# Another block order in two scratch tensors, the query activation without GpSimd, and background jobs six pairs later

## The edit

Three things change together. In hS and wS the order of the two outer dimensions is exchanged: the blocks that one store writes were 4 MB apart and are now 1 MB apart, as in aS. In query pairs the bias plus one is added where the products are joined on VectorE (and where ScalarE copies the first one), the exponential takes a bias of -1, and the last step is the larger of min(exp(q), 1) and q + 1; GpSimd's pass is gone. Job k runs beside pair k + 6 rather than pair k: its load is issued in pair k + 6, its signs and first sums fall in pair k + 7, and its last sum and its store in pair k + 8.

```diff
+J0 = 6
...
-    hS = ext("hS", [14, 4, 128, 8 * 512], "Internal", BF16)
-    wS = ext("wS", [7, 4, 128, 8 * 1024], "Internal", FP8)
+    hS = ext("hS", [4, 14, 128, 8 * 512], "Internal", BF16)
+    wS = ext("wS", [4, 7, 128, 8 * 1024], "Internal", FP8)
...
+            def join(g, k, c, bank):
+                if g >= NQ:
+                    return e.tensor_tensor(c, bank[:, :], c, ALU.add)
+                f = g + NQ if k in (1, 2) else g
+                return e.scalar_tensor_tensor(c, bank[:, :], bq1[:, f:f + 1], c,
+                                              ALU.add, ALU.add)
...
-                e.tensor_tensor(c_u3, PC[:, :], c_u3, ALU.add).then_inc(c22_s, 1)
+                join(g, 1, c_u3, PC).then_inc(c22_s, 1)
...
             def sq(g, k):
                 q = 4 * g + k
-                e.wait_ge(r_s, q + 1)
+                e.wait_ge(e_s, q + 1)
                 if q >= 3:
                     e.wait_ge(pm_s, 2 * (q - 3) + 2)
                 e.scalar_tensor_tensor(sq_t[q % 3], e_q, 1.0, CQ[k],
-                                       ALU.min, ALU.add).then_inc(sq_s, 1)
+                                       ALU.min, ALU.max).then_inc(sq_s, 1)
...
-                e.copy(c_11, PA[:, :]).then_inc(c11_s, 1)
+                e.activation(c_11, PA[:, :], AF.Identity, bias=bq1[:, g:g + 1]).then_inc(c11_s, 1)
...
-                e.activation(e_q, CQ[k], AF.Exp, bias=bq_t[:, f:f + 1]).then_inc(e_s, 1)
+                e.activation(e_q, CQ[k], AF.Exp, bias=cneg1[:]).then_inc(e_s, 1)
...
-                if 1 <= g <= NJ:
-                    sign_job(g - 1)
+                if J0 + 1 <= g <= J0 + NJ:
+                    sign_job(g - 1 - J0)
...
-            def rect(g, k):
-                q = 4 * g + k
-                f = g + NQ if k in (1, 2) else g
-                e.wait_ge(e_s, q + 1)
-                e.tensor_scalar(CQ[k], CQ[k], bq_t[:, f:f + 1], 0.0,
-                                ALU.add, ALU.max).then_inc(r_s, 1)
...
-                if 1 <= g <= NQ:
-                    rect(g - 1, 3)
-                if 2 <= g <= NJ + 1:
-                    job_sum(g - 2, 3)
-                if g < NQ:
-                    rect(g, 0)
-                    rect(g, 1)
-                if g < NJ:
-                    load_job(g)
-                if 1 <= g <= NJ:
-                    job_sum(g - 1, 0)
-                if g < NQ:
-                    rect(g, 2)
-                if 1 <= g <= NJ:
-                    job_sum(g - 1, 1)
-                    job_sum(g - 1, 2)
+                if J0 + 2 <= g <= J0 + NJ + 1:
+                    job_sum(g - 2 - J0, 3)
+                if J0 <= g < J0 + NJ:
+                    load_job(g - J0)
+                if J0 + 1 <= g <= J0 + NJ:
+                    job_sum(g - 1 - J0, 0)
+                    job_sum(g - 1 - J0, 1)
+                    job_sum(g - 1 - J0, 2)
...
-                    dst = hS[b0:b0 + nb, i // 8, :, i % 8 * 512:(i % 8 + 1) * 512]
+                    dst = hS[i // 8, b0:b0 + nb, :, i % 8 * 512:(i % 8 + 1) * 512]
...
-                dst = wS[:, k // 8, :, k % 8 * 1024:(k % 8 + 1) * 1024]
+                dst = wS[k // 8, :, :, k % 8 * 1024:(k % 8 + 1) * 1024]
...
-                if 2 <= g <= NJ + 1:
-                    job_store(g - 2)
+                if J0 + 2 <= g <= J0 + NJ + 1:
+                    job_store(g - 2 - J0)
...
-                src = hS[HBLK[PROD2[pi]] * 2 + tq, kt, :, :]
+                src = hS[kt, HBLK[PROD2[pi]] * 2 + tq, :, :]
```

More of the change, by code:

```diff
@@ L91, in build @@
         bq_t = sb("bq_tb", [128, H], F32)
+        bq1 = bq_t
+        cneg1 = sb("cneg1", [128, 1], F32)
         usc = sb("uscb", [128, HC], F32)
@@ L220, in build @@
         e_s = sem("e_s")
-        r_s = sem("r_s")
+        bq1_s = sem("bq1_s")
         sq_s = sem("sq_s")
@@ L302, in kv_sum @@
                 if st == 0:
-                    e.wait_ge(ones_s, 3)
+                    e.wait_ge(ones_s, 4)
                 for kh in range(KVH):
@@ L536, in vector_program @@
             e.memset(ceps6[:], 1e-6).then_inc(ones_s, 1)
+            e.memset(cneg1[:], -1.0).then_inc(ones_s, 1)
             ln_stats(0)
@@ L551, in vector_program @@
                     e.wait_ge(smalls_in, 16 * 5)
+                    e.tensor_scalar(bq1[:], bq_t[:], 1.0, None, ALU.add).then_inc(bq1_s, 1)
                 if st >= 2:
@@ L626, in c21 @@
                 e.wait_ge(u3_s, g + 1)
-                e.tensor_tensor(c_s1, PB[:, :], c_s1, ALU.add).then_inc(c21_s, 1)
+                join(g, 2, c_s1, PB).then_inc(c21_s, 1)
             def c12(g):
@@ L631, in c12 @@
                 e.wait_ge(u2_s, g + 1)
-                e.tensor_tensor(c_u2, PC[:, :], c_u2, ALU.add).then_inc(c12_s, 1)
+                join(g, 3, c_u2, PC).then_inc(c12_s, 1)
             def sq(g, k):
                 q = 4 * g + k
-                e.wait_ge(r_s, q + 1)
+                e.wait_ge(e_s, q + 1)
                 if q >= 3:
@@ L844, in copy_c11 @@
                 e.wait_ge(p_s["p2"], g + 1)
-                if g >= 1:
+                if g == 0:
+                    e.wait_ge(bq1_s, 1)
+                else:
                     e.wait_ge(sq_s, 4 * (g - 1) + 1)
-                e.copy(c_11, PA[:, :]).then_inc(c11_s, 1)
+                e.activation(c_11, PA[:, :], AF.Identity, bias=bq1[:, g:g + 1]).then_inc(c11_s, 1)
             def exp_q(g, k):
@@ L1173, in wd_load @@
                     e.wait_ge(mm2_s, 8 * group(1, pi - 1, 0))
-                e.dma_start(wd[i % 8], wS[WBLK[PROD2[pi]], kt, :, :]).then_inc(wd_in[i % 8], 16)
+                e.dma_start(wd[i % 8], wS[kt, WBLK[PROD2[pi]], :, :]).then_inc(wd_in[i % 8], 16)
             def s_store(n):
```

## What the kernel has to compute

```python
xn = _layernorm(x)
q = xn @ Wq.T + bq;  k = xn @ Wk.T + bk;  v = xn @ Wv.T + bv     # 16 heads of q, 4 of k and v
sq = elu(q) + 1;  sk = elu(k) + 1
kv = einsum('bhsd,bhse->bhde', sk, v)
norm = einsum('bhsd,bhd->bhs', sq, sk.sum(axis=2))
attn = einsum('bhsd,bhde->bhse', sq, kv) / (norm[..., None] + 1e-6)
s = attn @ Wo.T
hidden = relu((xn @ sign(up_weight).T) * up_scale)               # 8192 wide
out = (hidden @ sign(down_weight).T) * down_scale * output_scale
y = x + s * silu(out)
```

## Baseline

| what | value |
|---|---|
| median of 3 runs | 3091.45 us (3074.09 to 3096.53) |
| the profiled execution's own time | 3089.94 us |
| its span on the slowest core | 3088.4 us |
| a query pair, by the issues of the aS stores (557.18, 605.44, 653.48 us) | 48 us |
| an up pair with a job, by the issues of the hS stores (908.80, 953.25, 997.90 us) | 45 us |
| first hS store issued, last up pair's last product ended | 690.11 us, 2000.3 us |
| first matmul of the output projection | 2105.84 us |
| TensorE busy in 700 to 1800 us, granted clock | 635.70 of 1100 us, 0.79 |
| TensorE busy in 2300 to 3088 us, granted clock | 754.40 of 788 us, 0.98 |
| DMA engines' busy share, 290 to 700 us and 700 to 1800 us | 0.52 and 1.05 |

### Profiler output for the unedited kernel

How to read it: one execution, slowest core, us unless ns; L and a number is a source line. 1 busy time by engine, 2 the same in 40 slices (tenths; PEclk the granted TensorE clock), 3 DMA queues, 4 the chain that set the end, 5 groups by cost and what they waited for, 6 DMA issues and landing times.

```text
span 3088.4 us, 29650 instructions; the slowest of 8 cores (3005.4 to 3088.4 us)
## 1 busy us (share of the span) xinstructions
PE 2355.5 (76%) x10880; PEld 1053.5 (34%) x10880; DVE 1083.5 (35%) x1425; ACT 699.3 (23%) x691; POOL 575.3 (19%) x527
## 2 busy tenths in 40 slices
PE   5999877775565565466456568919999999999997
PEld 2555322222222222222122223404444444444443
DVE  4787555552222122222122223314510221014244
ACT  2332444452232233223223222200001000001011
POOL 0000545542221221222122110000000110002122
PEclk8999988887887787788777789959999999999998
DMA  7333446569999999999999999895372563336653
GB/s 186 135 125 81 81 98 104 101 108 123 92 114 113 101 105 117 101 108 111 108 98 112 113 90 87 93 151 122 119 243 102 176 186 109 112 137 190 206 158 116
DMA packets 168589, 381.03 MB, mean 123 GB/s; under 512 B 11136, under 2 KB 119680, under 8 KB 151680
## 3 DMA queue, kind: packets, MB, share of 16 engines
q1 hardware_dynamic: 130080, 247.48, 47.9%
q0 software_dynamic: 37648, 131.10, 24.6%
q10 hardware_dynamic: 720, 0.57, 0.1%
HBM read 339.26 MB, written 127.93 MB: 151 GB/s over the span
## 4 chain that ended last, share of the span: by engine, by line
PE 40%; DMA 39%; DVE 8%; issue 4%; POOL 3%; ACT 3%; another core or an unknown queue 3%; DVEq 0%; SPq 0%; ACTq 0%; POOLq 0%
DMA hS<-r 34%; PE psA L472 7%; PE psB L472 7%; PE psC L472 6%; PE psM L472 4%; PE ps_k L325 4%; PE ps_v L335 3%; PE psN L472 3%; PE psB L411 2%; ACT r L896 2%; POOL r L987 2%; DVE r L639 2%; DMA y<-r 2%; PE psA L411 1%
## 5 line engine op out<-in xcount | busy, mean ns | idle before, releaser
L411 PE MATMUL psA<-r 128*128 128x512 bf16 x1280 | 367.4, 449 | 494.1 <-ACT r L841 494.1
L411 PE MATMUL psB<-r 128*128 128x512 bf16 x1920 | 455.3, 390 | 0.0
L411 PEld LDWEIGHTS psA<-r 128*128 128x128 bf16 x1280 | 140.8, 112 | 704.7 <-issue 605.5
L472 PE MATMUL psA<-r 128*128 128x512 fp8e4 (+1 forms) x1120 | 259.0, 385 | 68.0 <-DMA r<-aS 64.0
L411 PE MATMUL psC<-r 128*128 128x512 bf16 x1280 | 293.5, 382 | 6.1 <-DVE r L622 6.1
L896 ACT ACTIVATE r<-r,uscb 128x1024 bf16<-128x1024 f32 x96 | 103.3, 1137 | 762.5 <-DMA hS<-r 756.3
L411 PEld LDWEIGHTS psB<-r 128*128 128x128 bf16 x1920 | 191.6, 100 | 236.0 <-issue 20.1
L595 DVE TENSOR_TENSOR r<-r 128x1024 bf16<-128x1024 bf16 x40 | 30.1, 751 | 686.0 <-ACT r L896 684.7
L472 PE MATMUL psC<-r 128*128 128x512 fp8e4 (+1 forms) x1120 | 253.2, 379 | 2.4 <-DVE r L733 2.4
L472 PE MATMUL psB<-r 128*128 128x512 fp8e4 (+1 forms) x1120 | 253.2, 379 | 0.0
L997 POOL DMA_DIRECT2D r<-dn_pre x64 | 35.7, 559 | 816.9 <-ACT r L880 816.8
(11 more groups left out here) (116 smaller groups left out, 2563.1 us busy)
## 6 DMA issues: line engine op xcount, KB each, us to landing
r<-hS SPq DMA_DIRECT2D x56, 1024.0 KB, 5.6
hS<-r SPq DMA_DIRECT2D x32, 1536.0 KB, 38.2
r<-dn_pre POOLq DMA_DIRECT2D x64, 512.0 KB, 23.9
r<-up_pre POOLq DMA_DIRECT2D x64, 512.0 KB, 25.3
wS<-r SPq DMA_DIRECT2D x32, 896.0 KB, 29.2
r<-wS SPq DMA_DIRECT2D x28, 1024.0 KB, 8.1
r<-x_own SPq DMA_DIRECT2D x16, 1024.0 KB, 5.2
r<-x_oth SPq DMA_DIRECT2D x16, 1024.0 KB, 4.8
```

Source lines behind the costliest of these rows:

```text
L411: mm = e.matmul(CHAIN[p][:, j * 512:(j + 1) * 512], w[:, c * 128:(c + 1) * 128], x[:, c * 1024 + j * 512:c * 1024 + (j + 1) * 512], start= ...
L472: mm = e.matmul(BK[b], hr[h % 4][:, c * 512 + tt * 128:c * 512 + (tt + 1) * 128], w[:, c * 1024 + piece * 512:c * 1024 + (piece + 1) * 512 ...
```

## Measured

The edit saved 21.0% of the run time.

The changed kernel takes 2428.72 us (median of 4 runs, 2427.20 to 2450.62), the kernel before 3082.77 us beside it: a ratio of 0.7902, 95% interval 0.7831 to 0.7972. The kernel before was run again with each of three sets of experiments, each on a chip of its own, and there it took 3136.72 to 3156.40, 3164.89 to 3175.26 and 3167.42 to 3190.97 us; each experiment is compared with its own set.

What follows compares the result with a forecast made beforehand. Up pairs were taken as bound by TensorE (24.2 us) and DMA engines (24 us), both close, hence 27 us a pair. Savings of 448 (up pairs), 112 (query pairs) and 60 us (wait) made 620 us less: 2470 us, range 2340 to 2650.

Steps and rivals of the forecast that it cites:

- The pitch as the cause: Stores into hS and wS in up pairs are slow because blocks lie 4 MB apart; aS at 1 MB took 6.0 us.
- Up pairs, 41 to 27 us each, 448 us less: The 32 up pairs, freed from waiting for the hS store, take 27 us each for 41: 448 us less.
- the DMA engines' demand: In an up pair, half loads 13.6 us, hS about 7 and wS 3.5: 24 us in all, near TensorE's 24.2.
- The store terms: DMA time of an up pair's stores at aS's pace: about 7 us for hS and 3.5 us for wS.
- Query pairs, 48 to 34 us, 112 us less: The 8 query pairs, without GpSimd's rectification and without jobs, take 34 us each for 48: 112 us less.
- The wait before the output projection, 105 us shortened by 60: Some 105 us of waiting for the last stores before the output projection should lose 60 us.
- The sum: The savings of up pairs, query pairs and the wait together: 620 us less, giving 2470 us.
- The way to a slower kernel: Pitch not the cause: eight jobs moved to up pairs cost 136 us, queries return 60, 3167 us; chance of slower 0.02.

## Review

### Why the prediction was right, and which terms were off

The main cause is the distance between the blocks of one store. It was 4 MB in the two scratch tensors hS and wS, and is 1 MB. At 4 MB a packet of 1 KB held a DMA engine for 191 ns, at 1 MB for 47 ns, so the store of a pair's sums landed in 10.9 us rather than 38.5 (11.5 with the pitch alone). With this part of the change alone the kernel took 2514.22 us beside some 3146 for the kernel before on the same chip, 632 us less; the new query activation, added to it, brought 56 more, and the later jobs, added last, 29.

**The pitch as the cause: right.** The prediction compared a store of 1536 KB into aS (blocks 1 MB apart, 6.0 us) with the same into hS (4 MB apart, 21.9 us even without a job) and blamed the pitch. That reading of one size at two pitches was the whole case, and it held. It left open which property of the pitch matters. The runs show that it isn't distance (5 MB between blocks: 2429.96 us) nor order (4 MB + 1 KB in the old order: 2429.43 us), and that the times follow how many different places modulo 4 MB a store's pieces fall on: 4 MB + 8 KB, which, so counted, shifts a block onto its neighbours' rows, stayed at 3113.75 us. The Trainium skill has a like effect in DMA: Bandwidth & Descriptors, section Latency and other measured facts: copies whose rows lay 4 MiB apart ran at 103 GB/s against 207 at 512 KiB, and a pad of 4 KiB brought the full rate. There the rows of a tile have the pitch, here the blocks, with rows 8 KB apart. The traces agree that 4 MB costs a loss (191 against 47 ns a packet). On the cure they differ, and here they decide: 4 KB cured it in part (82 ns, 2551.97 us), 8 KB not at all, 1 KB wholly. That fits rows 8 KB apart, which set the grid that the pad has to leave.

**Up pairs, 41 to 27 us each, 448 us less: direction and mechanism right, size too small.** Measured 41.9 to 24.4 us, 557.4 us less. Some 80 of the missing 109 us are the 27 us taken for 24.4, and some 30 are the stage before, put at 1310 us in all, which took 1339.8. The term that was mis-sized is the DMA engines' demand, put at 24 us a pair, so close to TensorE's 24.2 that 27 was taken for both together. In the trace the stores take 33.6% and the loads 52.2% of the engines' time: 8.2 and 12.7 us of a pair of 24.4, 21 in all. The store terms had been 7 and 3.5 us, by the landing time of a single store, 6.0 us for 1536 KB; by 47 ns a packet such a store holds the engines for 1536 x 47 / 16 ns = 4.5 us. TensorE was busy 694.63 of 700 us, at a granted clock of 1.00 (0.79 before).

**Query pairs, 48 to 34 us, 112 us less: right in kind, too large.** Measured 79.2 us less in all; a pair took 47.9 us before and 36.0 after, from the third on, and the first two pairs were shorter from the start. GpSimd's pass of 3.70 us between exponential and VectorE is gone, and the VectorE step that took 2.89 us takes 1.21. The second is due to the jobs and not to the pass: in the kernel before, the step took 1.22 us in the first pair, which has the pass and no job sums beside it. With the jobs put back beside the query pairs a pair took 40 us and VectorE's sums went from 0.69 to 2.41 us while GpSimd ran. The Trainium skill states, in SBUF — State Buffer, section Who interferes with whom, that a VectorE instruction with two SBUF inputs contends with a GpSimd instruction that reads SBUF; these rows agree. What holds a pair at 36.0 and not at TensorE's 128 x 3.45 / 16 = 27.6 us is a chain of short steps. The chain of waits of the changed kernel, 480 to 560 us, by line (L414 is the pairs' products):

```profile
by line: PE psB L414 18.7%; issue 15.8%; PE psA L414 13.5%; DVE r L651 10.7%; PE psN L386 5.7%; ACT r L878 5.0%; PE psC L414 4.7%; PE psM L395 4.4%; DVE r L622 3.0%; DVE r L662 2.9%; DVE r L584 1.8%; DVE r L605 1.8%; DVE r L587 1.8%; DVE r 
```

L414's products are 37% of it; the rest is issue and short steps of VectorE, ScalarE and TensorE's two attention products (L386, L395), one after the other.

**The wait before the output projection, 105 us shortened by 60: the step that failed.** It was read from the chain of waits, from 2000.3 to 2105.84 us, where neither the last product of the up pairs ends nor the first of the projection begins. TensorE's own timeline shows a wait from 2007.16 to 2071.14 us, 64.0 us, then 43.5: 20.5 us less. Nor was it a wait for the last stores, as forecast: in both kernels it ends with the first load of aS (46.55 us from issue to landing in the changed one), issued together with 16 loads of output weights that keep the DMA engines full (share 1.04 from 1374 to 1416 us). The weights' queue, 1340 to 1420 us:

```profile
q0 software_dynamic: 2259, 8.27, 68.2%
```

The layout of these loads did not change. The 20.5 us came with the pitch: with it alone the wait was 44.4 us.

**The sum.** 448 + 112 + 60 = 620 us was forecast and 2470 us, against 662.7 us between the spans and 2428.72 us; one term too small by 109 us hid two that were too large by 33 and 40. That the total came within 42 us is in part luck.

**The way to a slower kernel: its condition failed, its mechanism was real.** Had the pitch not been the cause, eight more up pairs with a job would have eaten what the queries gave, by 8 x 17 us. (The stores that this was read from, 37.6 us with a job and 21.9 without, differ by 15.7, which makes 126 us and not 136.) With the old pitch put back the kernel took 3178.78 us, beside 3136.72 to 3156.40 for the kernel before: query pairs fell to 282 us in all, and the up pairs, all with a job, waited for the job's store (27 to 40 us, read from a slower execution of 3231.39 us) and gave it all back. So the two other parts, worth 85 us at the new pitch, were together worth nothing at the old one, with the DMA engines full. What the activation alone is worth there was not run.

### What to carry to other kernels

When a store writes blocks at a regular distance, compare its landing time with one of the same size at another distance in the same trace, and turn the queue's share into engine time per packet; equal packets at 191 and 47 ns were an address problem, not one of size or number. Change the layout so that the pieces of one store spread over many offsets modulo the slow distance: exchange outer dimensions, or pad by much less than the row pitch (with rows 8 KB apart 1 KB cured this store, 4 KB in part, 8 KB not). When background work shares engines with the stage in front, moving it to another stage pays only where that stage has room.

### What the runs showed of the hardware

With a pad of 1 KB after each block of 4 MB the changed kernel took 2429.43 us, with a pad of 8 KB 3113.75 us, with none 3178.78 us. A slow store slows the stores beside it: with wS alone at 4 MB, the store into hS, at its fast pitch, landed in 20.4 us, not 10.9. The kernel before varied over the four sets of runs (3058.64 to 3190.97 us), the three cured kernels less (2426.12 to 2451.31 us). Two VectorE steps with both inputs in SBUF took 1.22 and 0.69 us alone and 2.89 and 2.41 beside GpSimd's job sums. And once the stores were out of the way the granted clock of TensorE in the up pairs rose from 0.79 to 1.00, with TensorE busy nearly all the time.
